# First row maxima on 128 rows with ScalarE statistics, and the whole feed-forward half as one interleaved program

### What is the reference?

```python
x = L0_attn_x                                   # (4, 1024, 128)
x = x + layernorm(attn(layernorm(x)))           # 16 heads of 64, rotary, causal softmax, output projection
x = x + layernorm(ffn(layernorm(x)))

def ffn(x):                                     # 4096 tokens, D = 128
    h = x @ lin0_w + lin0_b
    h = silu(h @ swi1_w1 + swi1_b1) * (h @ swi1_w2 + swi1_b2)
    scores = softmax(h @ gate_w.T)              # 8 experts, top 4, weights renormalised
    g = silu(einsum('td,edh->eth', h, exp_w1)); u = einsum('td,edh->eth', h, exp_w3)
    routed = einsum('te,etd->td', combine, einsum('eth,ehd->etd', g * u, exp_w2))
    shared = silu(h @ sh_w1) * (h @ sh_w3) @ sh_w2          # hidden width 256
    h = (routed + shared) @ lin1_w + lin1_b
    return silu(h @ swi2_w1 + swi2_b1) * (h @ swi2_w2 + swi2_b2)
```

### Which lines change?

Opening: of the first row maxima only those of head 0 keep 64 rows, the others take 128 and wait for one more transfer. The statistics of batches 1 to 3 move from VectorE to ScalarE (sums and squares by accumulation), and two more rotary sums move from GpSimd to VectorE. The small weights, the first batch of x and the experts' weights are loaded during attention.

Second half: one program without inner barriers. The norm of batch 0 and of batch 1 is made ahead of it; that of batches 2 and 3 runs inside it, behind expert chunks, with the inverse root on VectorE by four Newton steps. The order of the places is that of `ffn_plan`: first layers of blocks 0 to 3 with their shared experts, routed experts of blocks 0 to 3 with the first layers of blocks 4 to 7 between them, shared and routed experts of blocks 4 to 7, and each block's closing layers 8 places behind its last expert. The first linear layer takes three float16 products instead of a float32 one. The top 4 come from `max` and `match_replace`, in two halves. The product back lies 3 places behind, with 5 hidden buffers.

```diff
...
-X_STATS, X_RECIPROCAL, X_NORMAL = 4, 9, 26
+X_SUM, X_SQUARE, X_ROOT, X_RECIPROCAL, X_NORMAL = 6, (8, 15), 21, 24, 28
+DVE_SUMS = 6
...
+def norm_statistics(nc, M, chain, src, tiles):
...
+    std, rstd, half = M.std[:, span], M.rstd[:, span], M.bn[:, span, 0]
+    chain.seen(got)
+    got = chain.mark(nc.vector.tensor_scalar(std, M.mv[:, span, 1], EPS, None, ALU.add))
+    yield
+    chain.seen(got)
+    got = chain.mark(nc.vector.tensor_scalar(rstd.bitcast(I32), std.bitcast(I32), -0.5, ROOT_SEED, ALU.mult, ALU.add))
+    yield
+    for _ in range(NEWTON):
+        chain.seen(got)
+        got = chain.mark(nc.vector.scalar_tensor_tensor(out=half, in0=rstd, scalar=-0.5, in1=rstd, op0=ALU.mult,
+                                                        op1=ALU.mult))
+        yield
+        chain.seen(got)
+        got = chain.mark(nc.vector.tensor_tensor(half, half, std, ALU.mult))
+        yield
+        chain.seen(got)
+        got = chain.mark(nc.vector.scalar_tensor_tensor(out=rstd, in0=half, scalar=1.5, in1=rstd, op0=ALU.add,
+                                                        op1=ALU.mult))
+        yield
+    chain.seen(got)
...
+                    if (s, h, k) == (-1, 1, 0):
+                        pe.wait_ge(S.first_twin, 16)
...
-                    rows = HD if s < 0 else P
+                    rows = HD if s < 0 and h == 0 else P
...
+            def x_sums():
+
...
+                for n in range(TT, NT):
+                    if n % TT == 0:
+                        act.wait_ge(S.x_load[n // TT + 1], 16)
+                    nc.scalar.activation(junk[:, n - TT, :], M.y[:, n, :], ACT.Identity,
+                                         accum_out=M.mv[:, n, 0:1]).then_inc(S.x_sum, 1)
+                act.wait_ge(S.x_sum, NT - TT)
+                nc.scalar.activation(M.shift[:, TT:NT], M.mv[:, TT:NT, 0], ACT.Copy,
+                                     scale=-1.0 / D).then_inc(S.x_sum, 1)
+                act.wait_ge(S.x_sum, NT - TT + 1)
+
+            def x_squares(first, last):
+
+                for n in range(first, last):
+                    nc.scalar.activation(junk[:, n - TT, :], M.y[:, n, :], ACT.Square, bias=M.shift[:, n:n + 1],
+                                         accum_out=M.mv[:, n, 1:2]).then_inc(S.x_square, 1)
...
-                if s == -1 and u == X_STATS:
-                    act.wait_ge(S.var_ready[0], 3)
-                    nc.scalar.activation(M.std[:, TT:NT], M.std[:, TT:NT], ACT.Sqrt).then_inc(S.std_ready[0], 1)
+                if s == -1 and u == X_SUM:
+                    x_sums()
+                if s == -1 and u == X_SQUARE[0]:
+                    x_squares(TT, 2 * TT)
+                if s == -1 and u == X_SQUARE[1]:
+                    x_squares(2 * TT, NT)
+                if s == -1 and u == X_ROOT:
...
+                    nc.scalar.activation(M.std[:, TT:NT], M.mv[:, TT:NT, 1], ACT.Sqrt, scale=1.0 / D,
+                                         bias=M.eps[:]).then_inc(S.std_ready[0], 1)
...
-                        if s == -2:
+                        if r < DVE_SUMS:
...
-                if s == -1 and u == X_STATS:
-                    for b in range(1, B):
-                        dve.wait_ge(S.x_load[b + 1], 16)
-                    variance(range(TT, NT))
-                    dve.wait_ge(S.consts, 3)
...
+            for k, name in enumerate(("lin0_w", "swi1_w1", "swi1_w2", "lin1_w", "swi2_w1", "swi2_w2")):
+                sp.dma_start(M.wd[:, k, :], I[name]).then_inc(S.w_in, 16)
+            for k, name in enumerate(("lin0_b", "swi1_b1", "swi1_b2", "lin1_b", "swi2_b1", "swi2_b2")):
+                sp.dma_start(M.bias[:, k:k + 1], I[name].rearrange("(d o) -> d o", o=1)).then_inc(S.w_in, 16)
+            sp.dma_start(M.gate[:], I["gate_w"]).then_inc(S.w_in, 16)
...
+                if s + 2 == LAST:
+                    sp.dma_start(M.sin[:].rearrange("p (t d) -> p t d", d=D), M.x_tiles[:, 0:TT, :]).then_inc(S.x_again[0], 16)
...
+            sp.wait_ge(S.scores_ready, SU * LAST)
+            for j, (we, sh) in enumerate((("exp_w1", "sh_w1"), ("exp_w3", "sh_w3"), ("exp_w2", "sh_w2"))):
+                routed, shared = M.we[j][:, 0:E], M.we[j][:, E:E + NC]
+                sp.dma_start(routed, I[we].rearrange("e d h -> d e h")).then_inc(S.w_in, 16)
+                split = "(c h) d -> h c d" if j == 2 else "d (c h) -> d c h"
+                sp.dma_start(shared, I[sh].rearrange(split, h=H)).then_inc(S.w_in, 16)
...
 
...
+S1_AFTER, GATE_LAG, S2_AFTER, S2_LAST = (19, 22, 25, 28), 2, 8, 6
+BACK_LAG, HID = 3, 5
+SUM_FIRST, SUM_TILES = 3, 2
+ROOT_FIRST, ROOT_PIECES = 12, 2
+Z_FIRST = 27
+CUTS = (0, 4, 6, 7, 8)
+OUT_RATE = (2, 3)
+NORMALS = ((16, 18, 20, 22), (10, 11))
...
+def ffn_plan():
+
+
+    blocks = NT * P // BANK
+    half = blocks // 2
+    chunks = []
+    due = []
+
+    def routed(k0, later):
+        n = 0
+        for k in range(k0, k0 + half):
+            for c in range(E):
+                chunks.append(("expert", k, c))
+                n += 1
+                if n in later:
+                    chunks.append(("first", later[n], 0))
+                for x in [x for x in due if x[0] <= len(chunks)]:
+                    due.remove(x)
+                    chunks.append(("last", x[1], 0))
+            due.append((len(chunks) + S2_AFTER, k))
+
+    def shared(k0, count):
+        for k in range(k0, k0 + count):
+            for c in range(NC):
+                chunks.append(("expert", k, E + c))
+                for x in [x for x in due if x[0] <= len(chunks)]:
+                    due.remove(x)
+                    chunks.append(("last", x[1], 0))
+
+    for k in range(0, half, 2):
+        chunks += [("first", k, 0), ("first", k + 1, 0)]
+        shared(k, 2)
+    routed(0, {n: half + i for i, n in enumerate(S1_AFTER)})
+    shared(half, half)
+    routed(half, {})
+    last = chunks.index(("expert", blocks - 1, E - 1))
+    for x in due:
+        while x[1] == blocks - 1 and len(chunks) < last + S2_LAST:
+            chunks.append(None)
+        chunks.append(("last", x[1], 0))
+    places = chunks
+    chunks = [c for c in places if c]
+    at = {}
+    place = {c: n for n, c in enumerate(places) if c}
+    for k in range(blocks):
+        n = place["first", k, 0]
+        at.setdefault(max(0, n - 1), []).append(("lin0", k))
+        at.setdefault(n + GATE_LAG, []).append(("gate", k))
+        at.setdefault(max(0, n - 3), []).append(("turn", k))
+        n = place["last", k, 0]
+        at.setdefault(n + 2, []).append(("out", k))
+        at.setdefault(n - 2 if k == blocks - 1 else n - 3, []).append(("moe", k))
+        at.setdefault(n - 1 if k == blocks - 1 else n - 2, []).append(("lin1", k))
+    order = {"turn": 0, "moe": 1, "lin1": 2, "lin0": 3, "gate": 4, "out": 5}
+    for n in at:
+        at[n].sort(key=lambda x: (order[x[0]], x[1]))
+    return places, chunks, at
...
+def routing_steps(nc, M, S, R, dve, part, base):
...
+    then(nc.vector.tensor_reduce(small[:, 3, :, 0], R.top[:, :, 0:TOPK], AX.X, ALU.add))
+    then(nc.vector.memset(R.top[:, :, TOPK:E], -1.0))
+    yield
+    for k in range(0, N, 4):
+        for t in range(k, k + 4):
+            last = nc.vector.match_replace(out=R.left[:, t, :], in_to_replace=R.top[:, t, :], in_values=score[:, t, :],
+                                           imm_value=0.0)
+        if k + 4 == N:
+            then(last)
         yield
-        then(nc.vector.tensor_tensor(more[:, h], other[:, h], own[:, h], ALU.is_gt))
-        yield
-        then(nc.vector.tensor_tensor(more[:, h], more[:, h], same[:, h], ALU.add))
-        yield
-        then(nc.vector.tensor_reduce(rank[:, h], more[:, h], AX.X, ALU.add))
-        yield
-    then(nc.vector.tensor_scalar(rank[:], rank[:], TOPK - 0.5, None, ALU.is_lt))
-    then(nc.vector.tensor_tensor(rank[:], rank[:], score[:], ALU.mult))
+    then(nc.vector.tensor_tensor(R.left[:, :, 0:E], score[:, :, 0:E], R.left[:, :, 0:E], ALU.subtract))
+    then(nc.vector.reciprocal(small[:, 0], small[:, 3]))
+    then(nc.vector.tensor_tensor(M.comb[:, tiles], R.left[:, :, 0:E], wide(small[:, 0]), ALU.mult))
     yield
-    then(nc.vector.tensor_reduce(small[:, 3, :, 0], rank[:], AX.X, ALU.add))
-    then(nc.vector.reciprocal(small[:, 0], small[:, 3]))
...
+def ffn_block(nc, M, S, R, out):
...
+        return first_block[k, E - 1] + 1
+
...
+            def side(x):
+                kind, k = x
+                X = Z(x)
...
+                    z_taken(pe, items[z[x] - 2])
+                if kind == "turn":
+                    if k == 0:
+                        pe.wait_ge(S.z_dve, TB)
+                    elif k == 1:
+                        pe.wait_ge(S.z_act, TB)
+                    elif k < 4:
+                        pe.wait_ge(S.z_pool, TB * (k - 1))
+                    else:
+                        pe.wait_ge(S.z_late, TB * (k - 3))
+                    for t in range(TB):
```

(258 more changed lines are left out.)

902 lines of the change are left out of this document (390 added, 512 removed).

### What does the profiler show before the change?

One profiled execution on the slowest core, in us unless ns is written; L12 is line 12 of the kernel. 1 busy time (PEld: TensorE's weight loads), 2 busy tenths in 40 slices (PEclk: granted clock), 3 DMA queues, 4 the chain that ended last, 5 costly groups with the idle time before them and its releaser, 6 DMA issues. The chain is left out here.

```text
span 1302.4 us, 34679 instructions
## 1 busy us (share of the span) xinstructions
PE 1160.7 (89%) x13520; PEld 787.6 (60%) x13520; DVE 991.9 (76%) x2157; ACT 928.5 (71%) x2057; POOL 949.4 (73%) x988
## 2 busy tenths in 40 slices
PE   4689999999999999999999999999997398898983
PEld 1236676766766676776767676776776154565651
DVE  7859787877878787877879687786843749787857
ACT  3167878778787878778797878879797555454543
POOL 3529889898888889898888889888575425554524
PEclk8559999999999999999999999999999699999997
DMA  6542515252351515252351515253100400000002
GB/s 195 128 118 46 132 34 131 67 131 76 89 128 37 131 35 131 67 131 75 90 123 42 132 36 129 66 131 92 42 2 5 134 2 1 2 1 0 0 1 65
DMA packets 50635, 96.91 MB, mean 74 GB/s; under 512 B 6704, under 2 KB 23344, under 8 KB 48432
## 3 DMA queue, kind: packets, MB, share of 16 engines
q1 hardware_dynamic: 50480, 94.81, 29.6%
HBM read 58.47 MB, written 34.60 MB: 71 GB/s over the span
## 5 line engine op out<-in xcount | busy, mean ns | idle before, releaser
L651 POOL TENSOR_TENSOR Plo<-P,Phi 128x512 f16<-128x512 f32 (+3 forms) x640 | 537.7, 866 | 137.1 <-ACT P L389 136.5
L386 ACT ACTIVATE Phi<-psS 128x512 f16<-128x512 f32 (+3 forms) x768 | 384.1, 500 | 147.9 <-PE psS L254 105.2
L389 ACT ACTIVATE P<-psS 128x512 f32<-128x512 f32 (+3 forms) x640 | 307.0, 480 | 0.0
L248 PE MATMUL psS<-Q,K 128*128 128x512 f16 (+3 forms) x768 | 252.0, 328 | 42.0 <-DVE Plo L509 37.2
L272 PE MATMUL psO<-V,Plo 128*128 128x65 f16 x2304 | 288.1, 194 | 0.0
L268 PE MATMUL psO<-V,Phi 128*128 128x65 f16 x2304 | 286.8, 192 | 0.0
L270 PE MATMUL psO<-V,Phi 128*128 128x64 f16 x2304 | 285.9, 191 | 0.0
L558 DVE TENSOR_REDUCE pmax<-psX 128x1 f32<-128x512 f32 x384 | 252.7, 684 | 22.6 <-PE psX L330 14.8
L268 PEld LDWEIGHTS psO<-V,Phi 128*128 128x128 f16 x2304 | 219.3, 98 | 56.4
L251 PE MATMUL psS<-Q,K 65*128 65x512 f16 (+3 forms) x768 | 252.3, 329 | 0.0
L330 PE MATMUL psX<-K,Q 128*128 128x512 f16 (+5 forms) x768 | 231.8, 337 | 11.4 <-DVE V L546 5.1
(11 more groups left out here) (163 smaller groups left out, 2171.8 us busy)
## 6 DMA issues: line engine op xcount, KB each, us to landing
K<-k_way SPq DMA_DIRECT2D x48, 512.0 KB, 6.9
k_way<-HL SPq DMA_DIRECT2D x64, 256.0 KB, 4.2
q_way<-HL SPq DMA_DIRECT2D x60, 256.0 KB, 4.0
Q<-q_way SPq DMA_DIRECT2D x60, 256.0 KB, 7.1
Q<-q_way SPq DMA_DIRECT2D x15, 512.0 KB, 11.7
x<-in_x SPq DMA_DIRECT2D x4, 512.0 KB, 5.4
out<-x SPq DMA_DIRECT2D x8, 256.0 KB, 2.2
y<-in_x SPq DMA_DIRECT2D x3, 512.0 KB, 10.4
```

The lines of the kernel that those rows point to most:

```text
L248: nc.tensor.matmul(out, M.K1[:, p, h, j * P:(j + 1) * P], M.Q1[:, p, h, c:c + w], start=True, stop=False)
L386: nc.scalar.activation(M.Phi[:, U % NP_, 0:w], X, ACT.Exp, scale=SCALE)
L389: nc.scalar.activation(full, X, ACT.Exp, scale=SCALE).then_inc(S.exp_done, 1)
L651: nc.gpsimd.tensor_tensor(M.Plo[:, U % NP_, 0:w], M.P32[:, U % NP_, 0:w], M.Phi[:, U % NP_, 0:w], ALU.subtract).then_inc(S.lo_pool, 1)
```

### What were the times without the change?

| what | value |
|---|---|
| median of 3 runs | 1304.95 us (1304.2 to 1305.51) |
| the profiled execution | 1304.15 us, span 1302.4 us |
| TensorE busy | 1160.7 us (89%) |
| VectorE busy | 991.9 us (76%) |
| GpSimd busy | 949.4 us (73%) |
| ScalarE busy | 928.5 us (71%) |

### What did the forecast say?

TensorE was taken to bound attention, with VectorE setting the pace in part of the second half. The second half was put at 29 us less and the opening at 7 us less, giving 1268 us, range 1250 to 1286.

### Faster or slower?

New time over old: 0.973, so faster.

| | before | changed |
|---|---|---|
| median | 1304.9 us (1304.2 to 1305.51) | 1269.61 us (1268.78 to 1271.29) |
| ratio | | 0.973, 95% interval 0.9715 to 0.9746 |
| profiled span | 1302.4 us | 1269.5 us |
| TensorE / VectorE busy | 1160.7 / 991.9 us | 1144.4 / 984.4 us |
| ScalarE / GpSimd busy | 928.5 / 949.4 us | 959.6 / 945.5 us |

What follows compares the result with a forecast made beforehand.

Steps and rivals of the forecast that it cites:

- The frame of the second half: Everything after attention: about 297 us of the span before the change, 268 us with it, 29 us less.
- Its three parts: Second half: about 17 and 8 us ahead, 225 us interleaved stretch, about 18 us closing chain; sum 268 us.
- The 225 us of the stretch: Second half's interleaved stretch: 225 us, as TensorE needs about 222 us and VectorE sets the pace in places.
- TensorE's own need: Second half: about 222 us, with 154 us for 80 chunks, 33 us float32 matrices, 35 us linear layers, gates, transposes.
- VectorE sets the pace in the first routed half: Second half: a routed chunk costs VectorE 1.82 us; low parts, late norms and routing come on top, so it leads there.
- The opening: Before attention: 7 us less; VectorE loses about 10 us of statistics, gets 3 us of rotary sums; more if clock rises earlier.
- Attention: The attention stage: bound by TensorE and left alone by the change.
- ScalarE's run of sums holding up evictions: Opening: ScalarE's new run of sums may hold up evictions; no size of its own given.
- The way to the other side: In-order VectorE and ScalarE queues stall; chunks take 2.5 us instead of 1.93, 46 us more, 1315 us; chance of slower 0.04.

### Why was the prediction right?

The forecast was 1268 us, range 1250 to 1286 us, faster by far the likeliest; 1269.6 us was measured.

The main cause of the gain is that the second half's stages no longer stand in a row, so that TensorE is idle less: in the profiled executions, 32.9 us apart, its idle time after attention fell from 62.9 to 40.8 us. That is 22.1 of the 27.8 us that this half lost; TensorE's busy time fell from 233.6 to 227.9 us. The other 5.1 us lie before it: the opening got 7.2 us shorter and attention 2.1 us longer.

How far this is shown: with the closing layers and the final norms put behind the experts, in the same program without barriers, the kernel took 1284.7 us instead of 1269.6, its second half 280.0 us instead of 268.7, and TensorE stood still for the last 29 us. So the overlap at the end is shown by a run. The start, where 13.3 us of the idle time went, had no run of its own: the missing barriers, the earlier loads, the norm made for fewer tiles ahead and the float16 first linear layer lie in it together, and what each is worth is open.

- **The frame of the second half.** It was taken as 297 us before and was 296.5 us; foreseen after the change 268 us, measured 268.7 us.
- **Its three parts.** The start up to the first expert product was put at 17 + 8 = 25 us and took 22.7 us (64.1 us before). The interleaved stretch was put at 225 us and took 226.7 us. The end was put at 18 us and took 19.3 us. Each was within 2.3 us, and as the errors have both signs the sum was within 1 us.
- **The 225 us of the stretch were right by two errors that cancel.** It was taken as TensorE's need for the whole half, 222 us, and 3 us of waiting. But the first block's layers and the last block's closing layers were also counted in the start and the end, where TensorE was busy for 9.4 and 7.6 us. In the stretch itself TensorE was busy for 211.0 us and idle for 15.7: 11 us less work and nearly 13 us more waiting than foreseen. That they balance is luck.
- **TensorE's own need.** Put at 222 us (154 us of chunks, 33 us of gated layers, 35 us of the rest), it was 227.9 us. By their rows the four gated products took 35.5 us and the small layers 40.9 us: 7.6 (first linear), 9.6 (last linear), 7.9 (gates) and 15.8 us (transposes). Parts of the start and end ran at a granted clock of 0.70 and 0.60. Rows of neighbouring matmuls overlap, so these sums are upper values.
- **VectorE sets the pace in the first routed half.** True where the late norms stand, but the reason was counted wrongly: the term held float16 low parts, late norms and routing by their sizes, and not what the small steps of the inverse root cost beside GpSimd. Such a step takes 0.16 to 0.19 us when GpSimd is idle at its start; the 14 of 48 that started inside GpSimd's 1.16 us operation took 0.96 to 1.10 us and ended just after it. A chunk took 2.75 us there instead of 1.97 us, and that difference of 0.78 us is about what one such wait adds. With all 48 steps left out the kernel took 1262.3 us, 7.3 us less; that holds the steps' own length too. Elsewhere TensorE set the pace: from 1100 to 1187 us it was busy for 86.6 of 87 us.
- **The opening.** Foreseen: 7 us less, more of it if 128 rows bring the clock up earlier. The first attention unit started at 80.5 instead of 87.7 us; with the whole opening put back the kernel took 1276.1 us, 6.5 us more, with the first unit at 88.0 us. Both halves of the change count: with 64 rows put back alone the first unit started 2.4 us later and the kernel took 1272.1 us; with the statistics put back on VectorE alone it started 4.1 us later and the kernel took 1273.1 us. The total was met with two terms off. The statistics taken from VectorE were put at about 10 us; in the kernel before they stood on it from 39.2 to 45.8 us, 6.7 us, and with the 3 us of rotary sums added VectorE's busy time in the opening fell by 3.6 us. And 128 rows helped not only through the clock (0.83 from 60 to 80 us, against 0.50): at the same granted clock of 0.50 a pair of products took 0.43 us instead of 0.65 us, which the forecast had at nothing.
- **Attention** was taken as unchanged. It took 920.3 instead of 918.2 us, with the same number of instructions on every engine. Three more kernels with this very opening and attention took 917.8 to 921.6 us in it, so the 2.1 us are no cost of the change that could be told from the spread.
- **ScalarE's run of sums holding up evictions** was named as a danger: its 24 sums and their reads run from 41.9 to 49.0 us without a break, yet the maxima started at 42.2 us and ran on, so it cost nothing that shows.
- **The way to the other side,** chunks of 2.5 us throughout, happened in part: seven chunks in a row took 2.75 us each from 1068 to 1087 us, and six more from 1188 to 1204 us, in the second routed half; without norms or layers between them a chunk took 1.96 us (1054 to 1058 us).

### What carries over to other kernels?

Where stages follow each other behind barriers, add up what the busiest engine needs in all of them, see whether the second busiest fits beside it, and add one start and one end; here that sum came within 1 us for a half of 268.7 us, with two errors of 11 and 13 us in it that cancelled. Count the first and last block's work once, either in the ends or in the stretch, and give the stretch an allowance for waits. Give norms and sums a place between the heavy chunks: in the two orders tried, with closing layers and norms behind them, the kernel took 11 and 15 us longer. Small VectorE operations on SBUF operands are not free because they are small: see what GpSimd is doing when they start, and count them by the longer time.

### What did the runs show of the hardware?

- **The clock and the rows.** From 40 to 80 us TensorE, busy 35.8 of 40 us with all first maxima on 64 rows, stayed at a granted clock of 0.50; with 128 rows it was granted 0.60 and then 0.83, at less busy time (26.7 us). The edit that parts the two is the number of rows and one wait. In all five profiled kernels with 128 rows the granted clock of 60 to 80 us was between 0.76 and 0.87, in all three with 64 rows 0.50; from 20 to 40 us, ahead of any of these products, two of the five stood at 0.59 as the kernel with 64 rows put back did.
- **Rows at the same clock.** At a granted clock of 0.50 a product of 384 columns and the mask product of 128 columns behind it took 0.65 us from start to start with 64 contraction rows and 0.43 us with 128.
- **VectorE behind GpSimd.** Steps of 128x16 elements with two SBUF operands took 0.18 to 0.19 us alone and 0.96 to 0.98 us when they began about 0.2 us into a GpSimd operation of 1.16 us; the same happened to a step with one SBUF operand and float32 data (0.96 us). The product of a PSUM and an SBUF operand, 128x512, kept its 0.65 to 0.69 us beside the same GpSimd operation. Two more lines of the changed kernel, late in it:

```profile
1237.45 1.16 POOL L1616 TENSOR_TENSOR hid<-hid 128x512 f16<-128x512 f32 x1 [1.25 <-ACT hid L1293]
1237.57 1.06 DVE L209 TENSOR_SCALAR rstd_xy<-std_xy 128x8 int32<-128x8 int32 x1
1238.67 0.17 DVE L213 SCALAR_TENSOR_TENSOR bn_xy<-rstd_xy 128x8 f32<-128x8 f32 x1
```

The Trainium skill, "GPSIMD Engine Reference", section "8. Key points", says that GpSimd shares its SBUF interfaces with VectorE, with contention for VectorE instructions in a 2-port mode or with two SBUF inputs. The trace agrees for the steps with two SBUF inputs: those that start inside GpSimd's operation end within 0.05 us of its end, and the product with a PSUM operand is not delayed. In which mode the delayed steps with one SBUF operand ran, no trace here shows.
